# GpSimd's bias additions moved into their own batch's scores stretch, and a new order in the setup

## What was changed

On POOL, `add_bias` for batch b runs between `lo_probs(b, 3)` and `lo_probs(b, 5)` of batch b itself, in the last batch too; the two calls for batch 0 ahead of the batches are gone. In the setup, the mask is loaded before `w1` and has a semaphore of its own; DVE takes the masked keys and the low queries in turns, computes `w1`'s signs before the first row maximum, and has the statistics of batch 1 behind it; on ACT the normalization of batch 1 moves behind later exponentials.

```diff
@@ SP
             sp.dma_start(wq[:], ...).then_inc(wqk_loaded, 16)
+            sp.dma_start(mask_bc[:], mask.partition_broadcast(P)).then_inc(mask_loaded, 16)
             sp.dma_start(w1s[:], ...).then_inc(w1_loaded, 16)
-            sp.dma_start(mask_bc[:], mask.partition_broadcast(P)).then_inc(bcast_loaded, 16)
@@ POOL
             lo_probs(0, 0)
+            lo_probs(0, 1)
+            lo_probs(0, 2)
             pool.wait_ge(bias_set, 1)
-            add_bias(0, range(0, TH))
-            lo_probs(0, 1)
-            add_bias(0, range(TH, T))
-            lo_probs(0, 2)
             def batch(b, more):
                 lo_probs(b, 3)
-                if more:
-                    add_bias(b + 1, range(0, TH))
+                add_bias(b, range(0, TH))
                 lo_probs(b, 4)
-                if more:
-                    add_bias(b + 1, range(TH, T))
+                add_bias(b, range(TH, T))
                 lo_probs(b, 5)
@@ ACT, setup
             exponentials(0, 1)
-            normalize_attention(1, tiles_of(0))
             exponentials(0, 2)
             hi_probs(0, 0)
+            normalize_attention(1, tiles_of(0))
+            exponentials(0, 3)
             normalize_attention(1, tiles_of(1))
-            exponentials(0, 3)
             hi_probs(0, 1)
@@ DVE, setup
-            dve.wait_ge(bcast_loaded, 16 * 3)
-            for n in range(N2):
-                mask_keys(0, n)
-            lo_queries(0, range(QG))
+            dve.wait_ge(mask_loaded, 16)
+            mask_keys(0, 0)
+            lo_queries(0, range(0, 1))
+            mask_keys(0, 1)
+            lo_queries(0, range(1, QG))
...
-            stats_attention(1, range(T))
-            aggregate_attention(1)
-            row_max(0, 0)
-            row_max(0, 1)
-            center_attention(1)
             dve.wait_ge(w1_loaded, 16)
             negatives(sw1, w1s)
             signs(0, sw1, w1s)
-            row_max(0, 2)
-            turn_probs(0, 0)
+            row_max(0, 0)
+            stats_attention(1, range(TH))
+            row_max(0, 1)
+            stats_attention(1, range(TH, T))
+            aggregate_attention(1)
             dve.wait_ge(nh_set, 1)
             dve.tensor_tensor(Nl, ...)
+            row_max(0, 2)
+            turn_probs(0, 0)
+            center_attention(1)
             dve.wait_ge(bias_summed, 1)
+            dve.wait_ge(bcast_loaded, 16 * 2)
             dve.tensor_tensor(bias_bc[:], ps[:, 6, 0:D], bias_bc[:], ALU.add).then_inc(bias_set, 1)
```

More of the change, by code:

```diff
@@ L142, in preln_attention_ffn @@
         p_back = [sem(f"p_back{k}") for k in range(QUEUED)]
-        wqk_loaded, wvo_loaded, w1_loaded, w2_loaded, rows_loaded, bcast_loaded = (
-            sem(n) for n in ("wqk_loaded", "wvo_loaded", "w1_loaded", "w2_loaded", "rows_loaded", "bcast_loaded"))
+        wqk_loaded, wvo_loaded, w1_loaded, w2_loaded, rows_loaded, bcast_loaded, mask_loaded = (
+            sem(n) for n in ("wqk_loaded", "wvo_loaded", "w1_loaded", "w2_loaded", "rows_loaded", "bcast_loaded",
+                             "mask_loaded"))
         consts_set, rows_turned, cols_set, wkc_set, m_summed, mh_set, ml_set, c_summed, ccol_set = (
```

## What the kernel has to compute

```python
def attn(x):                                   # x is already layer-normalized
    Q = x @ Wq.T + bq; K = x @ Wk.T + bk; V = x @ Wv.T + bv
    scores = einsum('bqd,bkd->bqk', Q, K) / sqrt(256)
    scores = scores * gaussian_mask(1024)      # one factor for each key
    return einsum('bqk,bkd->bqd', softmax(scores), V) @ Wo.T + bo

def ffn(x):                                    # H = 1024, D = 256
    bw = lambda w: mean(abs(w), axis=1, keepdims=True) * sign(w)
    h = gelu(einsum('bsd,hd->bsh', x, bw(w1)) + b1, approximate=False)
    return einsum('bsh,dh->bsd', h, bw(w2)) + b2

x = x + attn(layernorm(x))
x = x + ffn(layernorm(x))
```

## Baseline

| | before |
|---|---|
| median of 3 runs | 1994.8 us (1993.89 to 1996.25) |
| profiled execution: time, span | 1987.19 us, 1985.4 us |
| PE busy | 1524.0 us (77%) |
| DVE busy | 1100.1 us (55%) |
| POOL busy | 1060.6 us (53%) |
| ACT busy | 882.0 us (44%) |
| chain that ended last, by engine | PE 30%, POOL 19%, DVE 18%, DMA 12%, SP's queue 9%, ACT 7% |
| mean granted clock of PE | 0.885 of full speed |

### Its profile

How to read it: one execution, slowest core, us unless ns; L and a number is a source line. 1 busy time by engine, 2 the same in 40 slices (tenths; PEclk the granted TensorE clock), 3 DMA queues, 4 the chain that set the end, 5 groups by cost and what they waited for, 6 DMA issues and landing times.

```text
span 1985.4 us, 21103 instructions
## 1 busy us (share of the span) xinstructions
PE 1524.0 (77%) x7709; PEld 1288.9 (65%) x7709; DVE 1100.1 (55%) x1576; ACT 882.0 (44%) x1238; POOL 1060.6 (53%) x1161
## 2 busy tenths in 40 slices
PE   6868598595886858869588795877858778586998
PEld 4657477474775747757476574766747567475777
DVE  5746476363764637646376553655536565364645
ACT  4635363443534435354353543535435354353533
POOL 3375462845627456283572735637366373664653
PEclk8989799797997979979799897898978989798999
DMA  5604325053350533405234052440624405143130
GB/s 157 128 8 82 89 42 129 0 85 85 52 119 0 91 79 58 113 1 96 74 65 106 0 100 71 64 106 7 102 62 64 106 11 115 45 64 85 28 80 22
DMA packets 107939, 138.50 MB, mean 70 GB/s; under 512 B 11822, under 2 KB 95164, under 8 KB 107836
## 3 DMA queue, kind: packets, MB, share of 16 engines
q1 hardware_dynamic: 107808, 137.15, 33.2%
q10 hardware_dynamic: 28, 0.01, 0.0%
HBM read 37.49 MB, written 16.78 MB: 27 GB/s over the span
## 4 chain that ended last, share of the span: by engine, by line
PE 30%; POOL 19%; DVE 18%; DMA 12%; SPq 9%; ACT 7%; issue 3%; DVEq 0%; POOLq 0%
PE ps L969 12%; PE ps L944 9%; DVE probs L754 7%; DMA xin<-in_L_attn_x_dram 6%; POOL probs L383 6%; SPq L295 5%; DVE probs L752 5%; DMA probs<-g 5%; POOL xin L401 4%; POOL rstd L390 3%; PE ps L1043 2%; POOL kl L375 2%; PE ps L1044 2%; POOL nmr L393 2%; DVE nmax L710 2%
## 5 line engine op out<-in xcount | busy, mean ns | idle before, releaser
L401 POOL TENSOR_TENSOR xin<-xin,bias_bc 128x256 f32<-128x256 f32 x128 | 91.0, 744 | 497.8 <-DMA xin<-in_L_attn_x_dram 497.8
L383 POOL TENSOR_TENSOR probs<-probs 128x512 fp32r<-128x512 f32 x256 | 322.8, 1285 | 59.6 <-ACT probs L506 58.0
L1043 PE MATMUL ps<-sgn,probs 128*128 128x256 f32 x1024 | 276.3, 305 | 76.2 <-DVE ys L762 74.6
L1010 PE MATMUL ps<-ident,probs 128*128 128x128 f32 x256 | 48.4, 350 | 335.7 <-ACT probs L518 335.7
L969 PE MATMUL ps<-probs,xnh 128*128 128x512 f32 x1024 | 297.2, 406 | 2.9 <-ACT probs L506 2.9
L1043 PEld LDWEIGHTS ps<-sgn,probs 128*128 128x128 f32 x1024 | 215.1, 210 | 88.5 <-DVE ys L762 84.7
L1044 PE MATMUL ps<-sgn,probs 128*128 128x256 f32 x1024 | 270.7, 300 | 0.0
L745 DVE TENSOR_TENSOR rows_l<-ps,rows_h 128x1024 fp32r<-128x1024 f32 x32 | 39.2, 1225 | 415.9 <-ACT rows_h L523 415.9
L1010 PEld LDWEIGHTS ps<-ident,probs 128*128 128x128 f32 x256 | 38.2, 180 | 348.9 <-ACT probs L518 348.8
L518 ACT ACTIVATE probs<-xin,nmr,rstd 128x256 f32<-128x256 f32 x128 | 72.8, 591 | 423.9 <-POOL kl L375 340.8
L718 DVE STREAM_TRANSPOSE probs<-probs 128x1024 f32<-128x1024 f32 x128 | 159.1, 1243 | 172.6 <-DMA probs<-g 171.4
(11 more groups left out here) (114 smaller groups left out, 3179.7 us busy)
## 6 DMA issues: line engine op xcount, KB each, us to landing
probs<-g SPq DMA_DIRECT2D x512, 128.0 KB, 3.4
xrow<-in_L_attn_x_dram SPq DMA_DIRECT2D x32, 512.0 KB, 8.3
xin<-in_L_attn_x_dram SPq DMA_DIRECT2D x32, 512.0 KB, 8.5
out_dram<-xin SPq DMA_DIRECT2D x31, 512.0 KB, 4.7
regrouped_rows<-xn SPq DMA_DIRECT2D x120, 128.0 KB, 4.8
w1s<-in_L_ffn_w_dram SPq DMA_DIRECT2D x1, 1024.0 KB, 8.6
w2s<-in_L_ffn_w_dram SPq DMA_DIRECT2D x1, 1024.0 KB, 10.7
mask_bc<-mask_dram SPq DMA_DIRECT2D x1, 512.0 KB, 9.7
```

What stands on the lines that cost most here:

```text
L383: pool.tensor_tensor(ptl(q)[:, half(n)], pt(q)[:, half(n)], pth(q)[:, half(n)].bitcast(F32), ALU.subtract).then_inc(ptl_set, 1)
L401: pool.tensor_tensor(xin[s][:, t, :], xin[s][:, t, :], bias_bc[:], ALU.add).then_inc(xbias_added, 1)
L1043: pe.matmul(bank, probs[:, 0, r, tile(j)], sgn2[:, j, :], start=j == 0, stop=False)
```

## Timing with the edit

Change in run time: -15.4%.

| | before | after |
|---|---|---|
| median | 1994.35 us (4 runs; 1987.66 to 1996.25) | 1686.7 us (4 runs; 1684.21 to 1688.14) |
| ratio, 95% interval | | 0.8461 [0.8439, 0.8483] |
| span of the profiled execution | 1985.4 us | 1685.2 us |
| PE busy | 1524.0 us (77%) | 1494.7 us (89%) |
| POOL busy | 1060.6 us (53%) | 1110.6 us (66%) |

The page's group of the bias additions after the change, which answers to the earlier trace rows: busy, mean ns | idle before, with its releaser where there is one.

What follows compares the result with a forecast made beforehand. The prediction took POOL's order, not its work, to set the end where the change acts. Fifteen batches at 20 us and 6 us of setup gave 1994.8 - 300 - 6 = 1689 us, range 1662 to 1730.

Steps and rivals of the forecast that it cites:

- The cause: POOL idles 33.48 us before the next batch's bias additions until its xin load lands, 497.8 us over the kernel.
- What would end last then: Ahead of PE's transposes: high keys, two rstd chains, low keys, normalizations; transposes at about 962.5, 18.7 us earlier.
- PE's clock: At PE's transposes: full clock is kept, 0.87 us after dense work against 1.97 behind the gap; 1.3 us more counted.
- 15 times 20 us: Over the batches: fifteen batches gain 20 us each, 300 us, with no later wait that gives this back.
- The additions in their new place: On POOL: the bias additions, 91.0 us in all, fall into the 33.48 us in which POOL was idle.
- The strongest case for slower: Load not the limit; additions in the scores stretch delay PE's low parts 5.5 us in 16 batches: 2083 us; slower 0.01.
- The setup: In the setup: mask no longer waits 7.85 us behind loads, signs (3.4 us) leave the chain; about 6 us together.

Runs made afterwards that it cites:

- the later high keys: The changed kernel with ACT's second high keys behind all four normalizations and POOL's first low keys ahead of the second rstd: 1674.37 us.
- a new order of DVE's work: The changed kernel with the later high keys, and DVE scaling output rows 4 and 5 before transposing the next batch's tile 2: 1683.08 us.

## Review

### Why the prediction was right

The forecast was 1689 us (1662 to 1730), the measurement 1686.7 us.

**The cause.** The kernel before lost its time in POOL's wait for a load that had nothing to do with the work behind it. In 15 of 16 batches POOL stood some 33 us ahead of the next batch's bias additions, until those rows had landed, and the low keys and rstd values that ACT and then PE needed stood behind it in POOL's program. The change took the wait out: POOL's 497.8 us of idle time there went to zero, and PE's waits for the normalized rows fell from 335.7 to 60.9 us. These 274.8 us and a clock that stayed up, 1.6 us in each of 15 batches, make 299 us, and the profiled executions differ by 300.2 us. With POOL's part of the change alone the kernel took 1691.3 us; with only the wait put back into the changed kernel it took 1991.0 us, the time of before. Two other ways around the same wait, in the kernel before, gave most of the gain as well: an earlier load 265 us (1727.0 us), and the same additions later in POOL's program 295 us (1695.7 us). So the cause is the wait's place ahead of the urgent work, and neither the additions nor whose rows they are.

**What would end last then.** The forecast followed the inputs that stay: ACT's high keys, two rstd chains, low keys 2.86 us, four normalizations with the second high keys among them, and put PE's transposes 18.7 us earlier, 8.4 us behind the end of the first high keys. PE's idle time ahead of them fell from 20.48 to 1.71 us, 18.8 us, and they now start 8.3 us behind the high keys (814.11 to 822.41). This held because the sum was carried to the next limit instead of crediting the whole 33.48 us of POOL's idle time, which would have given 502 us.

**PE's clock.** The forecast added 1.3 us for a clock that no longer drops, from transposes of 1.97 us behind the gap and 0.87 us behind dense work. The 0.87 us is only the part of the eight transposes that the chain shows; all eight took 1.03 us there, and 1.09 us in the changed kernel, so they save 0.9 us, and how the forecast comes to 1.3 us it does not say. With the matmuls behind them the clock was worth more: from the first to the second transposes of a batch it was 19.46 us before and 17.72 us after, 1.7 us (19.34 and 17.70 in the mean of 15 batches, 1.6 us). That the sum came out is thus partly luck, by some tenths of a microsecond in each batch. Before the change the granted clock over PE's gap fell to 0.50 (the 1.2 GHz level) and stayed there for the transposes and the first matmuls behind them; after it, with 1.71 us of idle time, it stays at 1.00 (2.4 GHz). The windows over the transposes, before and after (stretch, length, busy time of PE, its weight loads, DVE, ACT and POOL, granted clock of PE, share of the DMA engines, GB/s):

```profile
981.10:983.00 1.90, 1.82 (x9) 1.82 (x10) 0.00 (x0) 0.03 (x1) 1.90 (x2) 0.50 0.00 0
```

```profile
822.30:823.50 1.20, 1.09 (x9) 1.09 (x10) 0.00 (x0) 0.06 (x1) 1.20 (x2) 1.00 0.00 0
```

By the Trainium skill (TensorE: Matmul & The Clock Gate, Part 1: The HAM clock gate) the array's clock is gated by recent activity and has just two levels; the trace agrees, with 0.50 and 1.00 in these stretches. A test that filled PE's gap in the kernel before with unused matmuls in 14 batches brought only 4 to 12 us in all: in eight of 13 batches of its trace the clock still fell behind the fill. The five where it held have 17.70 us from the first to the second transposes, as after the change.

**15 times 20 us.** The forecast had 300 us, and POOL's part alone gave 300.8 us. That they agree within a microsecond is partly luck, as the single batches do not gain 20 us each. Between the profiled executions of before and of POOL's part alone, batches 1 to 13 gained 20.3 us each (264 us), a little more than 20. Batches 0 and 14 gained less, 12.3 and 16.5 us, as PE had idled only 15.5 and 16.3 us there before; batch 14 has no row loads ahead of its xin load, and batch 0 no store. The end behind them gained 2.4 us. Together this is 295 us; the profiled execution of before is one of its faster ones (1987.19 us, where the median beside POOL's part was 1992.07).

**The additions in their new place.** They were held to fit into POOL's idle time, at 91.0 us. They did, but at 134.0 us: 1079 ns each instead of 744. The groups of four took 2.79 us before, with DVE idle for most of that time, and 4.80 us in the scores stretch beside DVE's masking. One by one, 50 of the 128 additions met mostly DVE's masking of the keys or its low part of the rows and took 1.6 us in the mean; the other 78, beside DVE's transpositions and row maxima or beside no work of DVE, took 0.74 us. DVE was slowed as well: 29 of its 32 maskings began beside a POOL instruction and took 1.65 us in the mean, where they took 1.20 us before. The Trainium skill (GPSIMD Engine Reference, Specifications) has POOL share its SBUF interfaces with DVE, with contention when DVE's instruction has two inputs in SBUF; the trace agrees, since the masking and the low part of the rows are such instructions, and the transpositions and maxima are not. None of this reached the end: without any bias additions the changed kernel took 1685.5 us, the same within its interval. The strongest case for slower (the load was not the limit, and 5.5 us of additions hold up PE in 16 batches, 2083 us) is refuted by the same run.

**The setup.** 6 us were forecast, for a mask that no longer waits 7.85 us behind other loads and for 3.4 us of signs that leave the chain; 5.1 were measured (4 to 8.6) with the setup's part alone. But one term was read wrongly. The chain of before showed 7.85 us of a load's flight, and I booked it as the wait; DVE idled only 4.92 us there, and the load that released it was that of the second bias, since one semaphore counted the mask and both biases. The first scores started at 36.04 us before and at 32.97 us after in the profiled executions.

### What to carry to other kernels

In an engine that runs its program in order, work that is done early for the next round must not wait for a transfer ahead of work that this round needs: look for an idle time released by a DMA on an engine off the bottleneck, ask whether what stands behind it in the program is urgent, and move either the wait or the load. Size the gain at the engine that sets the end, from what arrives next there, not by the idle time that vanishes. Transfers follow the same rule: one whose data is wanted late should be issued behind the one that the next step waits for, even when its issue takes only 2.5 us. In a further version of the changed kernel, with the later high keys and a new order of DVE's work, moving the second regrouping of rows behind the transfers that PE's next matmuls needed took the time from 1683.1 to 1632.5 us. Without the new order of DVE's work the move was not run.

### What the runs showed of the hardware

Unused matmuls of 512 columns with plain float32 operands take 0.86 us each, in two records of 0.43 us, about four times the 0.22 us of the kernel's fp32r matmuls of the same width. As a fill they kept PE's clock at 1.00 while they ran, but in eight of 13 batches it was down to 0.50 for at least part of the next 8 transposes, after idle times of 2.0 to 3.9 us. After 1.3 to 1.9 us it stayed up in the other five.

The length of the idle time alone does not settle it. Ahead of the second transposes PE idles 2.1 to 2.2 us in each of these kernels, behind the same fp32r work. In the changed kernel these transposes took 1.09 us in all 16 batches; with the load issued earlier they took 1.3 to 1.97 us in 11 of 16, and with the later high keys 1.97 us in four. In one of these slow cases the granted clock was 1.00 over the idle time and 0.50 over the transposes. What decides between the two is not shown by any run here.

A wait of 5.72 us ahead of the weighted sum was followed by 2 us at 0.50 and cost about 2 us more on the 12 matmuls behind it.

A POOL addition of 128x256 float32 took 0.74 us in the mean beside DVE's transpositions and row maxima, which have one input, and 1.6 us beside instructions with two inputs in SBUF. With the additions moved behind the second bias they met other work: they took 1.70 us beside a DVE instruction with two inputs in SBUF, 1.18 us beside its cast, and 0.73 us beside one that takes one of its two inputs from PSUM.
